# The last steps of a pipelined attention written out by hand, in a two-layer kernel with routed experts

### Which function is being tuned?

```python
# x: 16 sequences of 128 rows of 128; ctx: 16 of 77 rows of 64; 16 heads of 8; 8 experts of 128 -> 512 -> 128
x = x + tanh(g_xattn[0]) * cross_attention(layernorm(x), ctx)        # layer 0: Wq, Wkv, Wo
x = x + tanh(g_ffn[0])   * top2_of_8_experts(layernorm(x), gelu)     # softmax gate, two largest renormalised
x = x + tanh(g_xattn[1]) * cross_attention(layernorm(x), ctx)        # layer 1: with biases
x = x + tanh(g_ffn[1])   * layernorm_(t + top2_of_8_experts(t, relu))  # t = layernorm(x); biases, gamma, beta
```

### Which lines change?

The pipeline now runs for B + 2 steps, and what is left of the last three pairs (THIRD = 11, PRIOR = 13, LAST = 15, named by their odd batch) is written out on each engine in a `tail`. There the last batch's weight sums stand ahead of its values, in another bank; the last pair is normalised by VectorE; in layer 0 the next keys and then four and four of the next values are placed between its parts, and the other eight are made after the expert stage; in layer 1 the weight turns stand in groups of 4, 2 and 10. The count is three matmuls, from cum and the two parts of mb, and no longer waits for the last addition to cum. GpSimd sends all four transfers of pair 9 in step 17, and works through the other twelve in an order of its own. `gate_weights` is the end of `route` as a function of its own.

```diff
-            for s in range(B + DEEP):
+            for s in range(B + 2):
...
+                def counted(b):
+
+                    cu = S["cu"]
+                    S["rk"].wait(pool, b)
+                    pool.tensor_tensor(cum[:, :], cum[:, :], mb[:, 0, :], ALU.add).then_inc(cu.sem, 1)
+                    cu.wait(pool, b, 1)
+                    pool.tensor_tensor(cum[:, :], cum[:, :], mb[:, 1, :], ALU.add).then_inc(cu.sem, 1)
+
+                def placed_rows(b):
+
+                    S["f4"].wait(pool, b)
+                    S["f2"].wait(pool, b)
+
+                def deviations(b):
+
+                    S["f1"].wait(pool, b)
+                    rsqrt(S["rs2"], b, frs[:, :, 1], frs[:, :, 0], fmv[:, :, 1], mhalf[:, 0:2])
+
...
                     if placed(s):
-                        b, cu = placed(s), S["cu"]
-                        S["rk"].wait(pool, b)
-                        pool.tensor_tensor(cum[:, :], cum[:, :], mb[:, 0, :], ALU.add).then_inc(cu.sem, 1)
-                        cu.wait(pool, b, 1)
-                        pool.tensor_tensor(cum[:, :], cum[:, :], mb[:, 1, :], ALU.add).then_inc(cu.sem, 1)
-                    for b, js in ((b8, (0,)), (b9, (1,))):
-                        if live_pair(b) and b.c < B - 3:
-                            S["f4"].wait(pool, b)
-                            S["f2"].wait(pool, b)
+                        counted(placed(s))
+                    for b, js in ((b8, (0, 1) if s.c == B + 1 else (0,)), (b9, (1,))):
+                        if live_pair(b):
+                            placed_rows(b)
                             for j in js:
                                 scatter(b, j)
-                    if s.c >= B + 4:
-                        b = placed(s)
-                        S["f4"].wait(pool, b)
-                        S["f2"].wait(pool, b)
+
+                def tail():
+                    counted(THIRD)
+                    placed_rows(THIRD)
+                    scatter(THIRD, 0, (0,))
+                    deviations(LAST)
+                    scatter(THIRD, 0, (1,))
+                    scatter(THIRD, 1, (0,))
+                    counted(PRIOR)
+                    scatter(THIRD, 1, (1,))
+                    for b in (PRIOR, LAST):
+                        placed_rows(b)
                         scatter(b, 0)
                         scatter(b, 1)
-                return step
+                return step, tail
 
...
-                def values(b):
+                def weighted(b):
 
                     S["ex"].wait(pe, b)
                     S["x2"].wait(pe, b.back(1))
@@ -851,10 +840,14 @@
                         pe.wait_ge(v_kept, b.c + 1)
                     elif b.c == 0:
                         pe.wait_ge(v_kept, 2 * B)
+
+                def values(b, o):
+
                     for c in range(NC):
                         for g in range(G):
-                            mm(bank[6][32 * g:32 * g + 32, 0:T], v_s[:, b.c, c, 32 * g:32 * g + 32],
-                               probs[b.slot(2)][g][:, c * T:(c + 1) * T], c == 0, c == NC - 1)
+                            ins = mm(o[32 * g:32 * g + 32, 0:T], v_s[:, b.c, c, 32 * g:32 * g + 32],
+                                     probs[b.slot(2)][g][:, c * T:(c + 1) * T], c == 0, c == NC - 1)
+                    ins.then_inc(S["pv"].sem, 1)
 
...
+                def project(b):
+
+                    S["rc"].wait(pe, b)
+                    o = bank[6][:, 2 * T:3 * T]
+                    if l == 1:
+                        mm(o, onesb[0:65, :], bo_3[:, :], True, False)
+                    mm(o, ons[:, :], wo[l][:, :], l == 0, True).then_inc(S["wo"].sem, 1)
+
+                def turn_rows(b, o):
+
+                    S["f2"].wait(pe, b)
+                    for j in range(2):
+                        ins = tr(o[:, j * P:(j + 1) * P], xfa[:, b.c - 1 + j, 0:D], P)
+                    ins.then_inc(S["t2"].sem, 1)
 
...
+                def tail():
+                    weighted(LAST)
+                    weights(LAST)
+                    values(LAST, bank[5])
+                    ranks(THIRD, Step(B + 2))
+                    logits(PRIOR, bank[7])
+                    project(LAST)
+                    if l == 0:
+                        pe.wait_ge(ld["w1"], 16 * len(LATE))
+                        tr(bank[1][:, 0:E], wr_nat[:, :], E)
+                        say(tr(bank[1][:, E:E + FC * E], b1_in[:, :], FC * E), "gate1")
+                        for g, o in enumerate((3, 4, 0)):
+                            keys(1, g, bank[o])
+                    else:
+                        pe.wait_ge(ld["wb1"], 16)
+                        pe.wait_ge(ld["wb2"], 16)
+                        for g in range(4):
+                            turn(g)
+                    ranks(PRIOR, Step(B - 1))
+                    turn_rows(LAST, bank[6])
+                    logits(LAST, bank[6])
+                    if l == 0:
+                        for b in range(8, 12):
+                            vals(1, b, bank[5][:, (b - 8) * NC * G * HD:])
+                    else:
+                        for g in range(4, 6):
+                            turn(g)
+                    ranks(LAST, Step(B - 1))
+                    for n, counted in enumerate((cum[:, :], mb[:, 0, :], mb[:, 1, :])):
+                        ins = mm(bank[6][:, COUNT:COUNT + E], onesb[:, :], counted, n == 0, n == 2)
+                    say(ins, f"count{l}")
+                    if l == 0:
+                        S["f4"].wait(pe, LAST, 1)
+                        for b in range(12, B):
+                            vals(1, b, bank[7][:, (b - 12) * NC * G * HD:])
+                        pe.wait_ge(ld["wa1"], 16)
+                        pe.wait_ge(ld["wa2"], 16)
+                    else:
+                        for g in range(6, 2 * E):
+                            turn(g)
+                return step, tail
 
...
-                steps(attention(l), more(l))
-                S["cu"].wait(pe, Step(B - 1))
-                S["f4"].wait(pe, Step(B - 1), 1)
-                say(mm(bank[7][:, 0:E], onesb[:, :], cum[:, :]), f"count{l}")
+                step, tail = attention(l)
+                steps(step, more(l))
+                tail()
                 if l == 0:
-                    layers[0]["x2"].wait(pe, Step(B - 1))
-                    for b in range(8, B):
-                        vals(1, b, bank[5 if b < 13 else 6][:, (b - 8) % 5 * NC * G * HD:])
-                    pe.wait_ge(ld["wa1"], 16)
-                    pe.wait_ge(ld["wa2"], 16)
-                else:
-                    for g in range(6, 2 * E):
-                        turn(g)
-                if l == 0:
-                    pe.wait_ge(v_kept, B + 8)
+                    hear(pe, "kza1_1")
                 unread(bank[4][:, :], 12)
                 end_phase(pe)
                 pe.wait_ge(phase, 4 + 8 * l)
                 pipeline(pe, NT, 8, 2, experts(l))
                 if l == 0:
+                    for b in range(8):
+                        vals(1, b, bank[3 + b // 4][:, b % 4 * NC * G * HD:])
                     end_phase(pe)
-                    unread(bank[4][:, :], 32)
+                    unread(bank[0][:, :], 30)
                     pe.wait_ge(phase, 8)
...
+                def tail():
+                    if l == 0:
+                        masked(1, 0, range(G), bank[3])
+                    else:
+                        for g in range(4):
+                            turn(g)
+                    S["t2"].wait(act, LAST)
+                    copied(LAST, bank[6])
+                    if l == 0:
+                        masked(1, 1, range(G), bank[4])
+                        masked(1, 2, range(G), bank[0])
+                        hear(act, "gate1")
+                        copy(gate[1][:, :], bank[1][:, 0:E])
+                        say(copy(b1_cols[:, :], bank[1][:, E:E + FC * E]), "gate1S")
+                    else:
+                        for g in range(4, 2 * E):
+                            turn(g)
+                    S["f3"].wait(act, LAST)
+                    say(act.activation(gexp[:, :], gap[:, :], ACT.Exp), f"gexp{l}")
+                return step, tail
 
...
+            def kept_from(batches, o, made):
+
+                dve.wait_ge(v_made, made + len(batches))
+                for n, b in enumerate(batches):
+                    values_kept(b, o[:, n * NC * G * HD:])
 
...
+                def divided(b, o):
+
+                    rc = S["rc"]
+                    S["pv"].wait(dve, b, 1)
+                    dve.reciprocal(den[:, :], bank[6][:, T:2 * T]).then_inc(rc.sem, 1)
+                    rc.wait(dve, b, 1)
+                    S["wo"].wait(dve, b.back(1))
+                    S["pv"].wait(dve, b, 2)
+                    dve.tensor_tensor(ons[:, :], o[:, 0:T], den[:, :], ALU.mult).then_inc(rc.sem, 1)
+
+                def residual(b):
+
+                    S["wo"].wait(dve, b)
```

(137 more changed lines are left out.)

34 lines of the change are left out of this document (8 added, 26 removed).

### Where does the old version spend its time?

One profiled execution on the slowest core, in us unless ns is written; L12 is line 12 of the kernel. 1 busy time (PEld: TensorE's weight loads), 2 busy tenths in 40 slices (PEclk: granted clock), 3 DMA queues, 4 the chain that ended last, 5 costly groups with the idle time before them and its releaser, 6 DMA issues.

```text
span 493.6 us, 16995 instructions
## 1 busy us (share of the span) xinstructions
PE 395.4 (80%) x5378; PEld 308.7 (63%) x5414; DVE 332.7 (67%) x1255; ACT 213.8 (43%) x608; POOL 239.4 (48%) x378
## 2 busy tenths in 40 slices
PE   8699999997468999999379988898567999999000
PEld 4366666664337999997136665565556999999000
DVE  4568888885585666665338899988445666666592
ACT  3545444441704444442045544444144666666022
POOL 7213366667641445544112436776671444445266
PEclk9789999998567999999659999999759999999555
DMA  7976000000111222221300001000211222221511
GB/s 197 288 215 188 3 19 24 26 29 24 40 41 33 67 72 65 69 70 39 85 11 24 24 24 35 24 25 29 72 50 38 67 67 65 69 61 54 162 51 53
DMA packets 38672, 32.06 MB, mean 65 GB/s; under 512 B 6984, under 2 KB 32245, under 8 KB 38613
## 3 DMA queue, kind: packets, MB, share of 16 engines
q1 hardware_dynamic: 34069, 21.86, 16.0%
q0 software_dynamic: 4544, 9.41, 6.0%
HBM read 20.26 MB, written 10.99 MB: 63 GB/s over the span
## 4 chain that ended last, share of the span: by engine, by line
PE 52%; DVE 23%; issue 9%; POOL 6%; DMA 3%; ACT 3%; ACTq 1%; DVEq 1%; POOLq 1%; SPq 0%
PE bank L689 47%; DVE mx L1301 7%; PE bank L692 5%; POOL xg_rows L588 2%; DVE room L1375 2%; DVE x L1286 1%; DMA o_rows<-room,ids 1%; ACT room L1151 1%; DMA room<-xg_rows 1%; POOL wa L666 1%; DVE mxp L1310 1%; ACTq L1148 1%; ACT room L1088 1%; DVE stats L1269 1%; DVE mxp L1312 1%
## 5 line engine op out<-in xcount | busy, mean ns | idle before, releaser
L641 POOL DMA_INDIRECT o_rows<-room,ids x78 | 78.4, 1005 | 99.4 <-DVE room L1493 48.6
L689 PE MATMUL bank<-room 128*128 128x128 f32 x624 | 85.2, 280 | 2.5 <-ACT room L1151 1.9
L689 PE MATMUL bank<-wa,room 128*128 x624 | 82.9, 276 | 0.7 <-ACT room L1146 0.5
L689 PEld LDWEIGHTS bank<-room 128*128 128x128 f32 x624 | 77.2, 195 | 5.7 <-ACT room L1151 3.1
L689 PEld LDWEIGHTS bank<-wa,room 128*128 128x128 f32 x624 | 76.1, 192 | 1.4 <-issue 1.3
L588 POOL DMA_INDIRECT xg_rows<-xfa,slots x64 | 65.2, 1019 | 21.3 <-issue 19.9
L1301 DVE TENSOR_REDUCE mx<-bank 128x4 f32<-128x324 f32 x128 | 54.3, 486 | 23.4 <-PE bank L689 22.8
L1088 ACT ACTIVATE room<-bank 128x384 f32<-128x384 f32 x128 | 52.4, 496 | 26.6 <-PE bank L689 26.6
L1470 DVE COPY room<-wa 128x512 f32 x78 | 33.3, 427 | 37.1 <-issue 32.1
L1024 ACT ACTIVATE room<-bank 128x128 f32<-128x128 f32 (+1 forms) x110 | 31.1, 283 | 59.8 <-PE bank L692 59.8
L1151 ACT ACTIVATE room<-bank,b_cols 128x128 f32<-128x128 f32 x156 | 44.5, 369 | 27.7 <-PE bank L689 27.3
(11 more groups left out here) (191 smaller groups left out, 682.8 us busy)
## 6 DMA issues: line engine op xcount, KB each, us to landing
room<-xg_rows SPq DMA_DIRECT2D x78, 65.5 KB, 1.8
wa<-in_L_ffn_w SPq DMA_DIRECT2D x1, 2048.0 KB, 10.3
wb<-in_L_ffn_W SPq DMA_DIRECT2D x1, 2048.0 KB, 17.6
ob<-o_rows SPq DMA_DIRECT2D x32, 64.0 KB, 1.9
wb<-o_rows SPq DMA_DIRECT2D x6, 256.0 KB, 4.4
o_rows<-room,ids POOLq DMA_INDIRECT x78, 2.2
x<-in_x SPq DMA_DIRECT2D x4, 256.0 KB, 4.1
xg_rows<-xfa,slots POOLq DMA_INDIRECT x64, 2.4
```

What stands on the lines that cost most here:

```text
L641: pool.indirect_dma_start(out=o_dram[l], in_=o_sb[t.slot(UN)][:, :], in_offset=None, out_offset=bass.IndirectOffsetOnAxis(ap=ids[t.slot(UN ...
L689: return pe.matmul(out_, lhsT, rhs, start=start, stop=stop)
```

### How fast was the old version?

| | before |
|---|---|
| median of 3 executions | 493.91 us (493.01 to 496.5) |
| profiled execution | 495.65 us, span 493.6 us |
| PE busy | 395.4 us (80% of the span) |
| DVE busy | 332.7 us (67%) |
| POOL busy | 239.4 us (48%) |
| ACT busy | 213.8 us (43%) |
| granted clock, 117.3 to 149.3 us (drain of layer 0) | 0.59 |
| granted clock, 149.3 to 156 us (first tiles of layer 0) | 0.66 |
| granted clock, 347.6 to 375.8 us (drain of layer 1) | 0.70 |
| granted clock, 375.8 to 381 us (first tiles of layer 1) | 1.00 |

### What was predicted before the run?

The prediction took the drains before the first expert tiles as the limit: expert counts and VectorE's following work in layer 0, GpSimd's transfers in layer 1. Its sum was 493.9 - 8.3 - 3.1 = 482.5 us, range 479 to 488.

### What happened to the run time?

Faster: a run takes 2.9% less time than it did.

The kernel after takes 480.7 us (median of 10, 478.77 to 484.76) against 495.87 us (median of 10, 493.01 to 496.5): a ratio of 0.9712 (0.9684 to 0.974). That is 15.2 us less between the medians, and 14.3 us less by the ratio. The profiled execution took 481.44 us, its span is 479.6 us.

What follows compares the result with a forecast made beforehand.

Steps and rivals of the forecast that it cites:

- That both chains matter, that layer 0 was bound by the counts and what follows them on VectorE, and that the count alone would not bring it all: Drains before the first expert tiles: layer 0 bound by counts, then VectorE's routing and copies to 149.16; layer 1 by transfers.
- Layer 0 saves 8.3 us: Layer 0's drain: ranks and count 8.5 us earlier, eight value copies still on the path; about 8.3 us saved.
- I took the keys at their old 4.40 us: Layer 0's drain: three key matmuls stay ahead of the last pair's turn, 119.64 + 4.40 = 124.04.
- near 128 us: Layer 0: from 124.0, 3.7 us for turn, copy, logits, choice; ranks and count near 128, 8.5 us earlier.
- the transfers don't bind in layer 0: Layer 0's drain: GpSimd's transfers end about 6 us earlier and are not the limit.
- Layer 1: the transfers bind, save 4.6, and a cold start costs 1.5, net 3.1: Layer 1's drain: count moves 8 to 9 us, transfers about 4.6; 1.5 subtracted for low clock at tiles; saves about 3.1.
- an old near-tie: Layer 1 before: count (365.22) and last transfer (371.0, 4.8 us ahead of the first turn at 375.80) end nearly together.
- The eight copies behind the expert tiles of layer 0 cost 0.3 us: Behind layer 0's tiles: 3.8 us of copies fit within 0.3 us of VectorE's 3.65 us wait.
- The sum, 482.5 us: Whole kernel: 493.9 - 8.3 - 3.1 = 482.5 us, range 479 to 488; chance of faster 0.93.

### Why was the prediction right, and where its terms were off?

**The cause.** Each layer's attention ends in a drain, and the first expert tile needs two things: GpSimd's transfers of rows landed, and VectorE done with counts, routing and, in layer 0, value copies. Both chains became shorter. The drains are counted from the last transposition of the softmax maxima, a step that both kernels reach in the same way, to the first tile. So counted, the drain of layer 0 went from 36.6 to 27.2 us and that of layer 1 from 33.0 to 27.0: 15.4 us, of which about 1.4 came back at the start of the tiles and 0.35 between the layers. The span shrank by 14.0 us, and the timed ratio is 0.9712 (0.9684 to 0.974). No single edit carries it. The new count alone, put into the kernel before, took off 4.8 us (ratio 0.9902, 0.9872 to 0.9933); taking it out of the kernel after cost 3.7. Putting the last pair's normalisation back on GpSimd cost 4.6 us; putting four value products and their copies ahead of the last pairs in layer 0 cost 3.5. All three undone together cost 8.45 us (by the ratios 8.7, give or take 2.4), and so account for somewhat more than half of the gain. Their overlap is in layer 0, where the two chains end within 0.4 us of each other: in the traces the single edits moved the first tile there by 6.9 us in sum and together by 4.3; in layer 1 by 4.0 and 4.2.

**What shortened GpSimd's chain.** The same sixteen transfers followed the last maxima in both kernels. Before, GpSimd waited twice in layer 0 for ranks from TensorE, 3.4 us in all, normalised the last pair for 1.58 us, and added its counts. The two waits, in the trace before:

```profile
117.54 0.20 POOL L617 TENSOR_TENSOR cum<-cum,mb 128x8 bf16<-128x8 bf16 x1 [1.89 <-PE bank L689]
...
127.62 0.20 POOL L617 TENSOR_TENSOR cum<-cum,mb 128x8 bf16<-128x8 bf16 x1 [1.52 <-PE bank L689]
```

After, it waited for no rank there, since two transfers of an earlier pair fill the time and the ranks are ready, and VectorE does the normalisation in 0.60 us. The end of the transfers moved 6.4 us in layer 0 and 5.0 in layer 1. The Trainium skill, Trainium Architecture — The Big Picture, section "The five engines, in one table", calls GpSimd 2 times slower than VectorE on streaming elementwise work; the traces of before and after show 2.6 times for the pair (1.58 against 0.60 us).

**What shortened VectorE's chain.** Three things. The counts no longer wait for GpSimd's last sum, which stood behind its transfers (the wait was 4.63 us in layer 0). And in layer 0 VectorE, which works in order, no longer stands 4.04 us before value copies whose keys and products TensorE was still making, while the logits of the pair before the last had been ready: it reads them 5.4 us after the last maxima, 12.9 before. Before (first block: the wait, the logits, and the first tile's turn released by VectorE's queue) and after (second block: the logits, and the list of tiles):

```profile
124.59 1.02 DVE L1203 TENSOR_TENSOR v_s<-bank,keep_v 128x384 f32<-128x384 f32 x2 [4.04 <-PE bank L689]
125.53 0.16 DVE L1319 COPY lg<-bank 128x16 f32<-128x16 f32 x1
...
149.26 0.48 PE L692 MATMUL bank<-ident,room 128*128 128x128 f32 x1 [4.42 <-DVEq L342]
```

```profile
117.49 0.16 DVE L1350 COPY lg<-bank 128x16 f32<-128x16 f32 x1
...
136.05 0.20 DVE L1513 TENSOR_TENSOR t_alt<-altbase,t_alt 128x39 f32<-128x39 f32 x1
```

The third: behind routing VectorE copies four values in layer 0 and not eight (1.95 us against 3.81). Eight of the sixteen copies of the drain moved behind the expert tiles, where they cost 0.35 us. So the first tile of layer 0 moved by 9.4 us and the copy of the counts by only 7.9: 1.9 us from the fewer copies, less 0.3 that the transfers, now last, took back.

**The steps of the prediction, one by one.**

- *That both chains matter, that layer 0 was bound by the counts and what follows them on VectorE, and that the count alone would not bring it all*: right.
- *Layer 0 saves 8.3 us*: it saved 9.4 at the first tile and gave 0.5 back. The first miss is a size. I took the keys at their old 4.40 us; they took 2.34, at the full clock, and did not hold the last pair's turn, which waited for the normalised rows instead. The last ranks came 13.5 us after the last maxima, where my "near 128 us" meant 15.3, so the count's matmul started 10.2 us earlier and not 8.5, and VectorE was done with all of its drain 9.7 us earlier (149.16 before, 138.94 after, each from its own maxima). Against that stood a step that I had wrong: *the transfers don't bind in layer 0*. They do, narrowly, at a cost of some 0.3 us: VectorE's list of tiles was ready at 136.25, the last transfer had landed at 136.61, and the row load for the first tile followed that. Because the two are so close, the normalisation put back on GpSimd moved the first tile by 2.06 us while the counts moved by only 0.7.
- *Layer 1: the transfers bind, save 4.6, and a cold start costs 1.5, net 3.1*: the transfers bind after and saved 5.0 (4.7 by the start of the last one), but the first tile moved 6.0 and the start cost 0.9, net 5.1. The missing microsecond is an old near-tie that I read the wrong way. Before, the last transfer began at 369.75; with the 2.30 us from start to landing that the trace after shows, it had landed near 372.05 (an estimate), while VectorE's list of tiles came at 373.25. In layer 1 too VectorE's chain was the later one before, by about 1.2 us (after, its list came at 355.31, 2.9 us ahead of the landing). That is also why the new count alone moved the first tile of layer 1 by 2.1 us and not by 0.7. The cold start varies: it cost 0.9 us in this trace, 2.0 in that of the kernel with the normalisation back on GpSimd, and 2.2 in that of the kernel with the value copies moved in layer 0. The end of the list in layer 1, before and after:

```profile
373.04 0.20 DVE L1448 TENSOR_TENSOR t_alt<-altbase,t_alt 128x39 f32<-128x39 f32 x1
```

```profile
355.11 0.20 DVE L1513 TENSOR_TENSOR t_alt<-altbase,t_alt 128x39 f32<-128x39 f32 x1
```

- *The eight copies behind the expert tiles of layer 0 cost 0.3 us*: 0.35. They end at 226.96, and the reload of the rows starts at 226.97.
- *The sum, 482.5 us*: measured 480.7. The two drains carry the difference, above all layer 1 (3.1 expected, 5.1 in the trace). The keys, 2.1 us faster in the trace after, are a part of it too.

**What is left open.** The kernel after with all three parts undone reaches 489.15 us, some 6 below the kernel before. In that gap lie the two transfers made earlier, the eight value copies moved behind the expert tiles of layer 0, the weight sums ahead of the values (they end 0.65 us earlier after the last maxima, by the traces), the order of turns in layer 1, and the slow keys; none of these was tried by itself. Two of them can be sized from the traces, as estimates. Before, the row load for the first tile of layer 0 started at 145.31; with the 1.90 us that the same load took after, the rows were there near 147.2, and the tile waited for VectorE's copies until 149.26, so the fewer copies are worth up to 2 us. And in layer 1, where there are no keys and no value copies, the kernel with the three parts undone still started its first tile 1.8 us earlier than the kernel before; GpSimd's wait of 1.89 us for ranks is gone there, which points to the earlier transfers.

### What carries over to other kernels?

When a stage ends in a join, list every chain that must arrive and the time at which each does, to the landing of the last transfer and not to the end of its instruction; a gain is worth the move of the later one, and here three edits that moved the first tile of layer 0 by 2.2, 2.1 and 2.7 us moved it by 4.3 together. Work for the next stage that fills waits in a software pipeline turns into a wait of its own in the last steps: an engine that runs in order then stands before a copy that nobody needs yet, with the critical pair's work ready behind it. And a running sum kept on a busy queue need not be waited for when its last term can be added by the consumer.

### What did the hardware show that I had not expected?

Three key matmuls (six passes of 462 columns) took 4.40 and 4.48 us at the lower level of TensorE's clock in two traces of the kernel before, and 2.34 us at the higher in six others. The granted clock fell about 7 us behind the last maxima in the slow cases (1.00 in the 2 us before that point, 0.52 and 0.50 in the 2 us behind it); in the kernel before with the new count alone, with the same instructions up to there, it was still 1.00 more than 9 us behind them. One pair of traces can therefore differ by 2.1 us in a drain with nothing changed; the sizes above rest on timed runs where the two disagree.

After the change TensorE idles longer before the tiles of layer 1, 4.78 us instead of 1.60, and the stretch from the first tile's turn to the fourth's took 5.60 us at a granted clock of 0.70 instead of 4.68 at 1.00. All eight traces pair in this way. In the four with 0.69 to 1.75 us of idle TensorE ahead of these tiles, the stretch took 4.68 or 4.69 us at 1.00. In the four with 4.78 to 5.65 us, it took 5.60, 5.75, 6.67 and 6.86 us, at 0.70, 0.65, 0.52 and 0.51, and not in the order of the idle time. So one kernel's trace doesn't tell the price of the idle time to better than about a microsecond. In layer 0 TensorE idles 6.54 instead of 4.42 us, with 0.53 instead of 0.65. Shorter drains are partly paid back there, 1.4 us in all in the trace of the kernel after: in layer 1 TensorE's other work of the drain ended 9.2 us earlier and the first tile only 6.0.
